# Low-rank products one group later, x_lo whole on VectorE from group 4 on, and v_lo held back behind it

### What is the reference?

```python
z1 = einsum('bfi,bir->bfr', x, v) / 256
z  = einsum('bfr,bor->bfo', z1, u) / 16
y  = einsum('bfi,oi->bfo', x, W) + fc_bias + z + cond[:, None, :]
out = x + gelu(y)
```

### What does the change do?

The diff touches five things. The loads of group 2 go ahead of cond and fc_bias. The bias is added once on VectorE (cond + fc_bias for all groups) and then split, where before cond and fc_bias were split and multiplied apart, so that the bias takes 8 rows and not 10. TensorE runs the first three groups half by half, in the order main, ranks, and from group 4 on ranks(g), main(g), finish(g - 1), so that the low-rank product of a group is finished one group later; ScalarE's and VectorE's orders follow. From group 4 on VectorE makes x_lo in one operation of 1024 columns, and GpSimd makes none of it, but waits for that operation before it makes v_lo. Whole groups are loaded five ahead.

```diff
@@ -21,12 +21,11 @@
 X_LEN, V_LEN, U_LEN = C * N, C * NQ * QR, NQ * D
 IN_LEN = X_LEN + V_LEN + U_LEN
 
-COND_ROWS = 2 * QB
-BIAS_ROWS = COND_ROWS + 2
+BIAS_ROWS = 2 * QB
 EARLY = 4
 PIECES = {"x0": (0, N), "x1": (N, N), "v": (X_LEN, V_LEN), "u": (X_LEN + V_LEN, U_LEN)}
 WARM_UP = 13
-LOOKAHEAD = 4
+LOOKAHEAD = 5
 YBUFS = 3
 
 
...
@@ -159,11 +152,11 @@
             def load(g):
                 sp.dma_start(raw[:, g * IN_LEN:(g + 1) * IN_LEN], packed[g]).then_inc(landed[g], 16)
 
-            def load_cond_rows(g):
-                for half, src in enumerate((f32(cond_hi[:, :]), cond_lo[:, :])):
+            def load_bias_rows(g):
+                for half in range(2):
                     at = QR + half * QB
                     sp.dma_start(f32(flat(u_lo_bias[g % 2][at:at + QB, :, :])),
-                                 src[QB * g:QB * (g + 1), :]).then_inc(bias_rows[g % 2], 16)
+                                 f32(bias_hl[QB * g:QB * (g + 1), half, :])).then_inc(bias_rows[g % 2], 16)
 
             def store(g):
                 sp.wait_ge(added, g + 1)
@@ -173,32 +166,29 @@
                 load_piece(0, f"x{c}")
                 sp.dma_start(w_raw[:, c, :], wT[:, c, :]).then_inc(w_landed[c], 16)
             load_piece(0, "v")
+            for g in (1, 2):
+                for piece in ("x0", "x1", "v"):
+                    load_piece(g, piece)
             sp.dma_start(cond_sb[:, :], cond).then_inc(cond_landed, 16)
-            sp.dma_start(fc_sb[:, :], fc_bias[None, :].to_broadcast([2, D])).then_inc(fc_landed, 16)
-            for piece in ("x0", "x1", "v"):
-                load_piece(1, piece)
+            sp.dma_start(fc_sb[:, :], fc_bias[None, :].to_broadcast([G * QB, D])).then_inc(fc_landed, 16)
             for g in range(2):
                 load_piece(g, "u")
-            for piece in ("x0", "x1", "v"):
-                load_piece(2, piece)
-            sp.wait_ge(fc_hl_ready, 1)
-            sp.wait_ge(cond_hi_ready, 1)
-            sp.wait_ge(cond_lo_ready, 1)
+            sp.wait_ge(bias_lo_ready, 1)
             for g in range(2):
-                sp.dma_start(f32(u_lo_bias[g][QR + COND_ROWS:QR + BIAS_ROWS, :, :]),
-                             f32(fc_hl[:, :]).unsqueeze(1).to_broadcast([2, NQ, D])).then_inc(fc_rows, 16)
-                load_cond_rows(g)
+                load_bias_rows(g)
             for piece in ("x0", "x1", "v"):
                 load_piece(3, piece)
             for g in (2, 3):
                 load_piece(g, "u")
+            for g in range(EARLY, LOOKAHEAD):
+                load(g)
 
             for g in range(G - 2):
                 if EARLY <= g + LOOKAHEAD < G:
                     load(g + LOOKAHEAD)
                 if g + 2 < G:
                     sp.wait_ge(y_done, g + 1)
-                    load_cond_rows(g + 2)
+                    load_bias_rows(g + 2)
                 store(g)
 
             for o in range(C):
@@ -216,9 +206,7 @@
         def _(pool):
             nc.gpsimd.memset(blocks[:, :], 1.0).then_inc(zeroed, 1)
             nc.gpsimd.memset(rows[:, :], 0.0).then_inc(zeroed, 1)
-            nc.gpsimd.memset(fc_keep[:, :], 1.0).then_inc(zeroed, 1)
-            pool.wait_ge(zeroed, 3)
-            nc.gpsimd.memset(fc_keep[0:1, :], 0.0).then_inc(fc_keep_ready, 1)
+            pool.wait_ge(zeroed, 2)
 
             nc.gpsimd.affine_select(out=blocks[:, :], in_=blocks[:, :], compare_op=ALU.is_ge, fill=0.0, base=0,
                                     pattern=[[-R, 2 * QB]], channel_multiplier=1).then_inc(diagonals, 1)
@@ -228,12 +216,7 @@
 
             nc.gpsimd.affine_select(out=rows[:, :], in_=rows[:, :], compare_op=ALU.not_equal, fill=1.0, base=-QR,
                                     pattern=[[-1, 2 * QB]], channel_multiplier=1).then_inc(diagonals, 1)
-
             pool.wait_ge(folded, 1)
-            nc.gpsimd.affine_select(out=row4[:, :], in_=row4[:, :], compare_op=ALU.is_ge, fill=1.0,
-                                    base=QR + COND_ROWS - 1, pattern=[[0, QB]],
-                                    channel_multiplier=-1).then_inc(ones_row, 1)
-            pool.wait_ge(ones_row, 1)
             for s in range(2):
                 nc.gpsimd.tensor_copy(
                     z1_sel[s][QR:QR + BIAS_ROWS, :].rearrange("p (q b f) -> p q b f", q=NQ, f=F),
@@ -243,6 +226,9 @@
 
             def split_v(g):
                 pool.wait_ge(v_hi_ready, g + 1)
+                if g >= EARLY:
+
+                    pool.wait_ge(x_lo_ready[1], g - 1)
                 nc.gpsimd.tensor_tensor(v_hl[g % 2][:, :, 1, :], v_of(g).rearrange("p (a r) -> p a r", r=QR),
                                         f32(v_hl[g % 2][:, :, 0, :]), ALU.subtract).then_inc(v_lo_ready, 1)
@@ -254,7 +240,7 @@
             def split_x_last(g):
                 pool.wait_ge(x_hi_ready, x_hi_count(g, 1))
                 nc.gpsimd.tensor_tensor(x_lo[g % 2][:, 1, :], x_of(g)[:, N:2 * N],
-                                        f32(x_hi[g % 2][:, 1, :]), ALU.subtract).then_inc(x_lo_ready[1], 1)
+                                        f32(x_hi[g % 2][:, 1, :]), ALU.subtract).then_inc(x_lo_last_ready, 1)
 
             for c in range(C):
                 pool.wait_ge(w_hi_ready, c + 1)
@@ -262,18 +248,19 @@
                                         ALU.subtract).then_inc(w_lo_ready, 1)
             split_v(0)
             split_v(1)
-            split_u(0)
-            split_u(1)
             split_x_last(2)
             split_v(2)
+            split_u(0)
             split_x_last(3)
             split_v(3)
+            split_u(1)
+            split_v(4)
             split_u(2)
-            for g in range(3, G):
-                if g + 1 < G:
-                    split_x_last(g + 1)
-                    split_v(g + 1)
+            split_u(3)
+            for g in range(4, LAST):
+                split_v(g + 1)
                 split_u(g)
+            split_u(LAST)
 
         @block.scalar
         def _(act):
@@ -333,32 +320,34 @@
             split_x_chunk(0, 1)
             split_w(1)
             split_v(0)
-            act.wait_ge(fc_landed, 16)
-            act.wait_ge(fc_keep_ready, 1)
-            nc.scalar.mul(fc_part[:, :], fc_sb[:, :], fc_keep[:, 0:1]).then_inc(fc_part_ready, 1)
             split_x(1)
             split_v(1)
-            split_u(0)
-            round_z1(0)
-            split_u(1)
             split_x(2)
             split_v(2)
-            round_z1(1)
+            round_z1(0)
+            split_u(0)
             split_x(3)
             split_v(3)
+            round_z1(1)
+            split_u(1)
             gelu(0)
+            round_z1(2)
+            split_x(4)
+            split_v(4)
+            gelu(1)
             split_u(2)
-            round_z1(2)
-            gelu(1)
+            round_z1(3)
             split_u(3)
-            for g in range(3, G):
-                if g < LAST:
-                    split_x(g + 1)
-                    split_v(g + 1)
+            for g in range(4, LAST):
+                split_x(g + 1)
+                split_v(g + 1)
+                gelu(g - 2)
+                split_u(g)
                 round_z1(g)
-                gelu(g - 1)
-                if g < LAST:
-                    split_u(g + 1)
+            round_z1(LAST)
+            gelu(LAST - 2)
+            split_u(LAST)
+            gelu(LAST - 1)
 
             for n, (q, o) in enumerate(LAST_PARTS):
                 act.wait_ge(y_part_done, n + 1)
@@ -374,6 +363,12 @@
                 nc.vector.tensor_tensor(x_lo[g % 2][:, c, :], x_of(g)[:, c * N:(c + 1) * N],
                                         f32(x_hi[g % 2][:, c, :]), ALU.subtract).then_inc(x_lo_ready[c], 1)
 
+            def split_x(g):
+
+                dve.wait_ge(x_hi_ready, x_hi_count(g, C - 1))
+                nc.vector.tensor_tensor(flat(x_lo[g % 2][:, :, :]), x_of(g), flat(f32(x_hi[g % 2][:, :, :])),
+                                        ALU.subtract).then_inc(x_lo_ready[1], 1)
+
             def add_residual(g):
                 dve.wait_ge(gelu_done, g + 1)
                 nc.vector.tensor_tensor(x_of(g), flat(py[g % YBUFS][:, :, :]), x_of(g), ALU.add).then_inc(added, 1)
@@ -414,35 +409,42 @@
             nc.vector.tensor_copy(x_hi[0][:, 0, :], x_of(0)[:, 0:N]).then_inc(first_x_hi, 1)
             split_x_chunk(0, 0)
             split_x_chunk(0, 1)
-            dve.wait_ge(cond_landed, 16)
-            nc.vector.tensor_copy(cond_hi[:, :], cond_sb[:, :]).then_inc(cond_hi_ready, 1)
-            dve.wait_ge(cond_hi_ready, 1)
-            nc.vector.tensor_tensor(cond_lo[:, :], cond_sb[:, :], f32(cond_hi[:, :]),
-                                    ALU.subtract).then_inc(cond_lo_ready, 1)
-            dve.wait_ge(fc_part_ready, 1)
-            nc.vector.tensor_tensor(fc_hl[:, :], fc_sb[:, :], f32(fc_part[:, :]),
-                                    ALU.subtract).then_inc(fc_hl_ready, 1)
             for c in range(C):
                 split_x_chunk(1, c)
             dve.wait_ge(mask_ready, 1)
```

(90 more changed lines are left out.)

### What does the profiler show before the change?

The page is one execution under the profiler, slowest core; times in us unless marked ns, Lnnn a source line. Parts: engine busy times, 40 slices in busy tenths (PEclk is TensorE's granted clock), DMA queues, the critical chain, the costliest instruction groups (busy, mean ns, idle before and its releaser), DMA issues.

```text
span 89.5 us, 1451 instructions
## 1 busy us (share of the span) xinstructions
PE 80.5 (90%) x473; PEld 69.9 (78%) x473; DVE 75.1 (84%) x95; ACT 67.3 (75%) x107; POOL 59.0 (66%) x62
## 2 busy tenths in 40 slices
PE   4899399699898999999999999999999999799930
PEld 3486288589786898898989898989898989489920
DVE  2538965837999999999999999999999999996940
ACT  6247798584998797988879879897979798828420
POOL 4637479384087888778795969595959595990000
PEclk9999999999999999999999999999999999999998
DMA  1899934996999798989897989898988970505174
GB/s 27 241 266 329 314 123 120 315 401 268 278 386 299 302 326 345 322 340 298 317 286 304 333 320 325 324 322 297 321 319 281 345 293 11 239 3 234 62 258 156
DMA packets 7560, 23.84 MB, mean 266 GB/s; under 512 B 950, under 2 KB 2240, under 8 KB 7552
## 3 DMA queue, kind: packets, MB, share of 16 engines
q1 hardware_dynamic: 7552, 23.74, 75.8%
HBM read 15.08 MB, written 8.39 MB: 262 GB/s over the span
## 4 chain that ended last, share of the span: by engine, by line
PE 61%; DMA 9%; SPq 8%; ACT 6%; POOL 5%; DVE 5%; issue 3%; ACTq 0%
PE py L477 35%; PE pz L468 12%; PE py L520 6%; PE py L515 6%; DMA cond_sb<-cond 5%; DMA raw<-packed 4%; POOL x_lo L256 3%; SPq L165 3%; POOL v_hl L246 3%; SPq L156 2%; ACT x_hi L310 2%; SPq L188 2%; ACT py L330 2%; DVE raw L379 1%; DVE cond_lo L420 1%
## 5 line engine op out<-in xcount | busy, mean ns | idle before, releaser
L256 POOL TENSOR_TENSOR x_lo<-raw,x_hi 128x512 fp32r<-128x512 f32 x14 | 18.1, 1290 | 15.5 <-ACT x_hi L310 14.0
L477 PE MATMUL py<-x_hi,w_hi 128*128 128x512 f32 (+1 forms) x68 | 26.0, 388 | 0.4 <-ACT w_hi L285 0.4
L477 PE MATMUL py<-x_lo,w_hi 128*128 128x512 f32 (+1 forms) x68 | 25.9, 386 | 0.0
L477 PE MATMUL py<-x_hi,w_lo 128*128 128x512 f32 (+1 forms) x68 | 25.6, 382 | 0.0
L374 DVE TENSOR_TENSOR x_lo<-raw,x_hi 128x512 fp32r<-128x512 f32 x18 | 21.2, 1182 | 1.7 <-ACT x_hi L299 1.5
L251 POOL TENSOR_TENSOR u_lo_bias<-raw,u_hi 64x512 fp32r<-64x512 f32 x16 | 20.5, 1284 | 0.9 <-ACT u_hi L317 0.9
L468 PE MATMUL pz<-x_hi,v_hl 128*128 128x256 f32 x64 | 16.3, 288 | 3.4 <-POOL v_hl L246 2.5
L379 DVE TENSOR_TENSOR raw<-py,raw 128x1024 f32<-128x1024 f32 x14 | 17.1, 1225 | 2.1 <-ACT py L330 1.6
L246 POOL TENSOR_TENSOR v_hl<-raw,v_hl 128x256 fp32r<-128x256 f32 x16 | 17.5, 1095 | 1.7 <-ACT v_hl L294 1.7
L468 PEld LDWEIGHTS pz<-x_hi,v_hl 128*128 128x128 f32 x64 | 12.1, 190 | 5.3 <-DVE x_lo L374 2.9
L468 PE MATMUL pz<-x_lo,v_hl 128*128 128x256 f32 x64 | 16.0, 283 | 0.0
(11 more groups left out here) (39 smaller groups left out, 78.7 us busy)
## 6 DMA issues: line engine op xcount, KB each, us to landing
raw<-packed SPq DMA_DIRECT2D x12, 896.0 KB, 7.1
outT<-raw SPq DMA_DIRECT2D x14, 512.0 KB, 4.2
raw<-packed SPq DMA_DIRECT2D x12, 256.0 KB, 4.2
raw<-packed SPq DMA_DIRECT2D x4, 128.0 KB, 4.3
outT<-raw SPq DMA_DIRECT2D x2, 256.0 KB, 2.9
outT<-raw SPq DMA_DIRECT2D x4, 128.0 KB, 2.1
w_raw<-wT SPq DMA_DIRECT2D x2, 128.0 KB, 3.4
u_lo_bias<-cond_hi SPq DMA_DIRECT2D x16, 8.0 KB
```

The costliest lines, as they stand in the source:

```text
L256: nc.gpsimd.tensor_tensor(x_lo[g % 2][:, 1, :], x_of(g)[:, N:2 * N], f32(x_hi[g % 2][:, 1, :]), ALU.subtract).then_inc(x_lo_ready[1], 1)
L477: return nc.tensor.matmul(y, w[:, c, o * P:(o + 1) * P], x[g % 2][:, c, cols], start=(c, n) == (0, 0), stop=False, skip_group_check=True)
```

### What were the times without the change?

| what | value |
|---|---|
| time, median of 3 (lowest to highest) | 91.51 us (90.88 to 91.76) |
| the profiled execution's own time | 91.23 us |
| span of its trace | 89.5 us |
| TensorE busy | 80.5 us (90%) |
| VectorE busy | 75.1 us (84%) |
| ScalarE busy | 67.3 us (75%) |
| GpSimd busy | 59.0 us (66%) |
| granted TensorE clock, mean | 0.997 |
| Gelu, 1024 columns, ScalarE, mean | 1002 ns |
| x_hi, 1024 columns, ScalarE, mean | 1053 ns |
| mask of z1, VectorE, mean | 690 ns |
| the two operations that split z1, VectorE, mean | 683 and 691 ns |
| x_lo half, v_lo, u_lo on GpSimd, mean | 1290, 1095, 1284 ns |

### What was predicted before the run?

TensorE was taken to set the pace from group 4, and the start of group 4's ranks to set the end; 2.7 + 1.5 + 0.5 - 0.4 = 4.3 us over 91.5 gave 95.8 us, range 92.3 to 98.3.

### Did it help?

Change in run time: +10.5%.

The changed kernel took 101.13 us (100.7 to 101.3); the kernel before, run beside it, 91.58 us. The ratio is 1.105, 95% interval 1.098 to 1.112: slower by 9.6 us. The profiled execution took 101.04 us, its span is 99.3 us (89.5 before, so 9.8 more). Times are medians of all executions of a run; ratios leave out those in a slower state that the chip falls into now and then, so a ratio can differ from the quotient of its two times.

A forecast was written before the change was run, and what follows sets the result against it.

The forecast's parts named there:

- From group 4 on TensorE sets the pace and nothing changes there: Steady stretch from group 4: TensorE's products follow without a gap, one group every 4.66 us, so it gives nothing.
- a whole x_lo with GpSimd held back: VectorE from group 4: an uncontended 1024-column add takes 1.23 us, about as much as a contended half's 1.18 us.
- Group 3 is issued 2.7 us later: Start: cond at about 11 us, bias ready near 14, four issues, group 3's loads at 16.3 us, not 13.54.
- The chain behind the landing grows by 1.5 us: Group 3's landing to ranks of group 4: operations put ahead of gelu(0) and split_z1(2) add about 1.5 us.
- Ranks of group 5 wait for about 0.5: After ranks of group 4: ranks of group 5 wait about 0.5 us for x_hi, x_lo and v_lo.
- At the end ranks of the last group wait less, minus 0.4: End of the kernel: a shorter wait saves 0.4 us, which a late bias row may take back.
- The sum of 4.3 us: Whole kernel: 2.7 + 1.5 + 0.5 - 0.4 = 4.3 us over 91.5 us.
- The strongest rival: Follow-up forecast for TensorE's early gaps: half clock causes part of the loss, full clock saves 1 to 2.4 us; no chance given.

### Why was the prediction wrong in size?

The main cause of the 9.6 us: the loads of groups 3 and 4 stand, in the sync engine's program order, behind the wait for the split bias, and the change makes that bias ready at 16.3 us where its parts were ready at 9.4 us. Most of that is the landing of cond, at 12.5 us and not at 7.3, since cond and fc_bias now stand behind six pieces of groups 1 and 2. Group 3's first piece was issued at 19.0 us and not at 13.5, and TensorE ran dry. Two runs show it from both sides: with all loads issued ahead of the wait the changed kernel took 95.7 us beside 92.0 for the kernel before (+4.2% in place of +10.5%, so 6.4 points or some 5.8 us are these loads'), and with the new bias and load order put into the kernel before, and nothing else, that took 97.1 us beside 92.0. The second cause is the last stretch, which grew by 2.8 us with the low-rank products one group later. The first, and larger, lies in the part of the change that the title does not name, the bias and the order of the loads.

Point by point:

- "From group 4 on TensorE sets the pace and nothing changes there": right for the pace, 4.66 us a group in both traces. From the first matmul of ranks of group 5 to that of ranks of group 15 the changed kernel took 45.5 us, the kernel before 46.1; but the changed one does one low-rank product less in it (0.95 us) and waits 0.3 us longer at its end, so nothing was gained. The estimate that a whole x_lo with GpSimd held back costs about as much as a contended half was right too (1.25 us against 1.18), and with this part alone the kernel took 90.8 us beside 92.2, 1.7% faster. VectorE, though, came late into the loop: it worked without a gap from 37.9 us to the last group and caught up by only 0.1 us a group (4.55 against 4.66). The longest chain runs through it, and TensorE's wait ahead of ranks of group 15 is for an x_lo that VectorE began 0.4 us after its x_hi was there.
- "Group 3 is issued 2.7 us later": the first step that failed. The mechanism was right, the size half; it was 5.5 us. Of the missing 2.7 us, 1.75 are the landing: the estimate had cond in place at 11 us, but cond landed at 12.5 and fc_bias, the last that the bias waits for, at 12.7. 0.55 are the three operations, which took 3.55 us and not 3, and 0.4 the four issues. The three were long since GpSimd made x_lo, v_lo and u_lo of the first groups beside them: in the kernel before with the new bias, where GpSimd was idle or began after VectorE, they took 0.70, 0.43 and 0.69 us, 1.8 in all. By the Trainium skill, SBUF — State Buffer, section "Who interferes with whom", a VectorE instruction with two SBUF inputs contends with a GpSimd one that reads SBUF, over ports that are an exclusive lock. The trace agrees: the add and the subtraction took 0.96 and 1.65 us here, as the last section shows.
- "The chain behind the landing grows by 1.5 us": right, 1.4 (9.6 to 11.1 us).
- "Ranks of group 5 wait for about 0.5": too small. TensorE stood for 1.1 us ahead of them, and the stretch grew by 1.2.
- "At the end ranks of the last group wait less, minus 0.4": wrong in sign, and the second step that failed. TensorE waited 1.0 us ahead of them and not 0.7, and the stretch from those ranks to the last matmul grew by 2.8 us (7.4 to 10.2). The lag puts the low-rank product of group 13 and its Gelu into the end, and ScalarE rounds u of the last group only after rounding z1 and that Gelu, with GpSimd's u_lo behind it. With the product of group 13 alone put back the stretch took 9.3 us, and the time changed by nothing that can be measured (1.096 against 1.105, intervals overlapping); with u of the last group rounded first as well it took 8.5 us. So, by one trace of each, 0.8 us of the growth is the product, 0.9 ScalarE's order, and the 1.1 that stay go by the trace through the Gelu and residual add of group 13, whose buffer the last group needs. The prediction had looked at TensorE's queue and not at what ScalarE has in a row there.
- The sum of 4.3 us was thus short by 2.7 us for the late issue, 0.7 for group 5, and 2.1 from there to the end (-0.4 forecast; measured -0.6 in the loop, +2.8 in the last stretch, -0.5 behind the last matmul, 1.7 together). That makes 9.8 us, the growth of the span. That the loop shows -0.6 does not bear out the -0.4: it is the product that moved out, not a shorter wait.

Also missed: the prediction spoke of group 3 alone. With group 3's loads moved ahead of the wait, the kernel still took 100.1 us beside 92.2. Group 4's load, behind the same wait, landed at 27.5 us, the split z1 of group 2 stands on VectorE behind x_lo of group 4, and TensorE was idle for 5.65 us.

The strongest rival was the granted clock, at half speed from about 19.8 to 29.8 us in the changed kernel. With matmuls of zeros in the gaps it stayed at full speed and the time was 101.9 us beside 92.2, a ratio of 1.104 against 1.105. From the rounding of v of group 3 to the split z1 of group 2 the chain took 9.74 us at either clock: slow matmuls were not on the path.

Still open: of the 4.2% that stay once the loads are early, 3.0 us are there by ranks of group 5. The chain goes through the bias rows (landed at 19.0 us), which wait for the same late bias, and the new orders of ScalarE and VectorE behind them; no run parts the two. The other part is the longer end, 10.15 us in that run too. The low-rank products one group later were not put into the kernel before by themselves.

### What carries over to other kernels?

Before an operation is moved or merged, look which queue waits for it and what stands behind that wait: a bias of 8 KB rows held back 900 KB loads of all later groups, because one engine issues them in order. Loads that depend on nothing go ahead of the wait, all of them, since moving only the first lets the next become the limit. When work is put off by one stage, write out the last stage engine by engine: what was hidden in the loop stands in a row at the end.

### What did the runs show of the hardware?

GpSimd's x_lo and v_lo of group 2 and its u_lo of group 0 in the changed kernel, and a residual add of VectorE in its loop:

```profile
11.88 1.30 POOL L242 TENSOR_TENSOR x_lo<-raw,x_hi 128x512 fp32r<-128x512 f32 x1 [1.01 <-ACT x_hi L286]
13.14 1.18 POOL L232 TENSOR_TENSOR v_hl<-raw,v_hl 128x256 fp32r<-128x256 f32 x1
14.29 1.46 POOL L237 TENSOR_TENSOR u_lo_bias<-raw,u_hi 64x512 fp32r<-64x512 f32 x1
...
44.52 1.22 DVE L374 TENSOR_TENSOR raw<-py,raw 128x1024 f32<-128x1024 f32 x1
```

- In these traces a VectorE operation with all its inputs in SBUF that began while GpSimd was at work ended as if it had waited for GpSimd and then run at full speed. GpSimd ended at 13.18, 14.32 and 15.75; VectorE's add, cast and subtraction of the bias ended at 13.71, 14.60 and 16.29. Each is GpSimd's end, less 0.15 us, plus the time that the operation takes alone (0.69, 0.42, 0.69): 13.72, 14.59, 16.29. The same sum gives 39.33 us for a whole x_lo that met u_lo of GpSimd (end 38.25, 1.23 alone), and 39.33 was measured. The cast, with one SBUF input, was held up too. GpSimd's ends in the trace are rough, so the 0.15 us is no more than what makes these four fit.
- GpSimd waits in turn. In the kernel before with the new bias alone, its u_lo began at 13.62 us, 0.07 after VectorE's subtraction, and took 1.77 us where it takes about 1.3 elsewhere; the subtraction took its usual 0.68.
- VectorE's operations that read one input from PSUM were not held up: the residual add above began while GpSimd's v_lo ran (44.03 to 44.77 us), and its 1.22 us is what it takes elsewhere.
- The clock fell at about 19.8 us after TensorE had been busy to 16.6 us and then had two gaps of 1.2 and 0.6 us, shorter than the 1.5 us gap of the kernel before at 9.8 us, after which its records show no fall (granted clock 1.00 from 7 to 16 us; in the changed kernel 0.50 from 20 to 25). Matmuls of 256 columns followed each other every 0.21 us and not 0.12, so it was one step, from 2.4 to 1.2 GHz.
